# Feed-forward weights of the first row loaded in finer pieces, and the second row's statistics moved from block 3 to block 1

## The edit

The first gate/up half comes in three pieces (128, 128 and 256 columns of each contraction half) instead of two (128 and 384). The first half of the down weight comes as two transfers of two blocks each, the second half as one of four. Part numbers are then: 0 and 1 columns 0 to 127, 2 and 3 columns 128 to 255, 4 and 5 columns 256 to 511, 6 down blocks 0 and 1, 7 down blocks 2 and 3, 8 down blocks 4 to 7, 9 and 10 columns 512 to 1023. Parts 2 and 3 together and part 6 get semaphores of their own; SP issues parts 2, 3, 6, then 4, 5, 7, 8, and the second half (9 and 10) after part 5 is split. ScalarE and VectorE split part 6 ahead of block 0's SiLU and product, parts 4 and 5 at block 0, 7 at block 1, 9 and 10 at block 2, 8 at block 3. TensorE waits for each contraction half's part by itself: block 1 for 2 and 3, block 2 for 4 and 5, block 4 for 9 and 10; down 0 for 6, down 2 for 7, down 4 for 8. In the first row the next row's statistics move to block 1 and normalising to block 3, as in later rows.

```diff
-    rest = half - LEAD
+    rest = half - 2 * LEAD
...
-    pieces.append([(wgu_v[:, c, :, 0:LEAD], (c * 2 * LEAD, 2 * LEAD, 2),
-                    [gate_up_cols(w, 0, LEAD, c) for w in wgu_s]) for c in range(DC)]
-                  + [(wgu_v[:, c, :, LEAD:half], (DC * 2 * LEAD + c * 2 * rest, 2 * rest, 2),
-                      [gate_up_cols(w, LEAD, rest, c) for w in wgu_s]) for c in range(DC)])
-    pieces.append([(wd_v[:, i:i + FC // 2, :], (i * D, FC // 2 * D, FC // 2),
-                    [w[:, i:i + FC // 2, :] for w in wd_s]) for i in (0, FC // 2)])
+    pieces.append([(wgu_v[:, c, :, i * LEAD:(i + 1) * LEAD], ((i * DC + c) * 2 * LEAD, 2 * LEAD, 2),
+                    [gate_up_cols(w, i * LEAD, LEAD, c) for w in wgu_s]) for i in range(2) for c in range(DC)]
+                  + [(wgu_v[:, c, :, 2 * LEAD:half], (DC * 4 * LEAD + c * 2 * rest, 2 * rest, 2),
+                      [gate_up_cols(w, 2 * LEAD, rest, c) for w in wgu_s]) for c in range(DC)])
+    pieces.append([(wd_v[:, i:i + n, :], (i * D, n * D, n),
+                    [w[:, i:i + n, :] for w in wd_s]) for i, n in ((0, 2), (2, 2), (4, 4))])
...
-    SPLIT_ORDER = (0, 1, 2, 3, 4, 5, 6, 7)
+    COLS_FROM = {1: 2, 2: 4, FC // 2: 9}
+    DOWN_FIRST = 3 * DC
+    SPLIT_ORDER = (0, 1, 2, 3, 6, 4, 5, 7, 9, 10, 8)
...
-        order = {(0, 0): 5, (0, 1): 6, (0, 2): 7, (1, 2): 8, (1, 4): 9, (1, 6): 10, (1, 7): 11,
+        order = {(0, 0): (4, 5), (0, 1): (7,), (0, 2): (9, 10), (0, 3): (8,),
...
-        load_piece(0, skip=LEAD_PARTS)
-        load_piece(1)
+        for src, at, _ in pieces[0][LEAD_PARTS:2 * LEAD_PARTS]:
+            sp.dma_start(raw_view(0, at), src).then_inc(second_in, 16)
+        src, at, _ = pieces[1][0]
+        sp.dma_start(raw_view(1, at), src).then_inc(down_first_in, 16)
+        load_piece(0, skip=2 * LEAD_PARTS)
+        load_piece(1, skip=1)
...
-        sp.wait_ge(part_split, split_at(3))
+        sp.wait_ge(part_split, split_at(5))
...
         high(2, 3)
+        high(DOWN_FIRST)
         gate_part(0, 0)
-        high(4)
...
-            if c == (1 if b else 3):
+            if c == 1:
                 mean_and_variance(b + 1)
-            elif c == (3 if b else 4):
+            elif c == 3:
                 normalise(b + 1)
...
         low(2, 3)
+        low(DOWN_FIRST)
         hid_part(0, 0)
-        low(4)
...
-            if first and c in (1, FC // 2):
-                pe.wait_ge(part_split, split_at({1: 3, FC // 2: 7}[c]))
             for k in range(DC):
+                if first and c in COLS_FROM:
+                    pe.wait_ge(part_split, split_at(COLS_FROM[c] + k))
...
-            if first and c in (0, FC // 2):
-                pe.wait_ge(part_split, split_at(4 if c == 0 else 5))
+            if first and c in (0, 2, FC // 2):
+                pe.wait_ge(part_split, split_at({0: DOWN_FIRST, 2: 7, FC // 2: 8}[c]))
```

More of the change, by code:

```diff
@@ L427, in build @@
     x_in, lead_in, clock_tile = sem("x_in"), sem("lead_in"), sem("clock_tile")
+    second_in, down_first_in = sem("second_in"), sem("down_first_in")
     ident_loaded, const_in = sem("ident_loaded"), sem("const_in")
@@ L505, in parts_at @@
     def parts_at(b, c):
-        order = {(0, 0): 5, (0, 1): 6, (0, 2): 7, (1, 2): 8, (1, 4): 9, (1, 6): 10, (1, 7): 11,
-                 (2, 2): 12, (2, 4): 13, (2, 6): 14, (2, 7): 15, (3, 0): 16, (3, 1): 17}
-        return (order[b, c],) if (b, c) in order else ()
+        order = {(0, 0): (4, 5), (0, 1): (7,), (0, 2): (9, 10), (0, 3): (8,),
+                 (1, 2): (11,), (1, 4): (12,), (1, 6): (13,), (1, 7): (14,),
+                 (2, 2): (15,), (2, 4): (16,), (2, 6): (17,), (2, 7): (18,), (3, 0): (19,), (3, 1): (20,)}
+        return order.get((b, c), ())
     def split_at(n):
@@ L526, in parts, with landed @@
                 n += 1
-    def landed(eng, k, lead=False):
-        if lead:
+    def landed(eng, n, k):
+        if n < LEAD_PARTS:
             eng.wait_ge(lead_in, 16 * LEAD_PARTS)
[L532 to L536, removed]
+        elif n < 2 * LEAD_PARTS:
+            eng.wait_ge(second_in, 16 * LEAD_PARTS)
+        elif n == DOWN_FIRST:
+            eng.wait_ge(down_first_in, 16)
+        else:
+            loaded, start = (raw_in, 0) if k < FFN_PIECES else (attn_in, FFN_PIECES)
+            apart = (2 * LEAD_PARTS, 1)
+            eng.wait_ge(loaded[k % RAW_SLOTS], 16 * sum(
+                len(pieces[i]) - (apart[i] if i < 2 else 0)
+                for i in range(start, k + 1) if i % RAW_SLOTS == k % RAW_SLOTS))
     def turned_back(i, t, q):
@@ L746, in high @@
                 if n in which:
-                    landed(act, k, n < LEAD_PARTS)
+                    landed(act, n, k)
                     nc.scalar.activation(hi, raw_view(k, at), ACT.Copy).then_inc(part_hi, 1)
```

## The computation

```
xn = _layernorm(x, axis=-1)
s = _L0_attn_ref(xn, Wq, bq, Wk, bk, Wv, bv, Wo, bo, gamma, beta)
gate, up = split(xn @ w_gate_up.T)
g = _silu((silu(gate) * up) @ w_down.T)
return x + s * g
```

## Baseline

| | |
|---|---|
| median of three runs | 619.94 us (619.69, 619.94, 621.44) |
| the profiled execution | 620.45 us |
| span in the profile, first to last instruction | 618.6 us |
| mean granted TensorE clock | 0.995 |
| busy: TensorE, VectorE, ScalarE, GpSimd | 603.6, 477.8, 429.9, 295.5 us |

### Profiler output for the unedited kernel

The page is one execution under the profiler, slowest core; times in us unless marked ns, Lnnn a source line. Parts: engine busy times, 40 slices in busy tenths (PEclk is TensorE's granted clock), DMA queues, the critical chain, the costliest instruction groups (busy, mean ns, idle before and its releaser), DMA issues.

```text
span 618.6 us, 10684 instructions
## 1 busy us (share of the span) xinstructions
PE 603.6 (98%) x3366; PEld 524.4 (85%) x3366; DVE 477.8 (77%) x1126; ACT 429.9 (69%) x1025; POOL 295.5 (48%) x238
## 2 busy tenths in 40 slices
PE   8999999999899999999999999999999999999995
PEld 5888888888787888898989888888889888888984
DVE  7645555533888787887898788889877988998897
ACT  5434444534888787776987787688787777968853
POOL 1000000000046755554689755448985735569882
PEclk9999999999899999999999999999999999999999
DMA  8700131020488889978396977858699786667941
GB/s 271 249 4 34 69 102 68 1 68 1 121 225 232 233 248 257 245 194 222 118 259 206 249 242 208 243 150 228 198 246 277 186 246 153 189 187 222 296 130 34
DMA packets 66758, 110.01 MB, mean 178 GB/s; under 512 B 7312, under 2 KB 44816, under 8 KB 64656
## 3 DMA queue, kind: packets, MB, share of 16 engines
q1 hardware_dynamic: 66128, 108.89, 62.4%
q10 hardware_dynamic: 576, 0.46, 0.2%
HBM read 64.69 MB, written 44.63 MB: 177 GB/s over the span
## 4 chain that ended last, share of the span: by engine, by line
PE 87%; DVE 5%; ACT 3%; issue 1%; POOL 1%; DMA 1%; SPq 1%; POOLq 0%; DVEq 0%; ACTq 0%
PE bank L1141 35%; PE down_ps L1141 16%; PE down_ps L1302 13%; PE down_ps L1201 7%; PE bank L1170 7%; PE bank L1168 7%; PE bank L1252 2%; ACT probs L828 2%; DMA raw<-in_wd 1%; POOL pT_lo L695 1%; DVE res L997 1%; DVE xn_b L977 1%; DVE probs L1051 1%; DVE probs L1074 1%; DVE cT_lo L1107 0%
## 5 line engine op out<-in xcount | busy, mean ns | idle before, releaser
L695 POOL TENSOR_TENSOR pT_lo<-probs,pT_hi 128x512 fp32r<-128x512 f32 x150 | 191.5, 1298 | 75.1 <-ACT pT_hi L838 74.3
L828 ACT ACTIVATE probs<-probs,least 128x384 f32<-128x384 f32 (+3 forms) x240 | 132.3, 554 | 33.3 <-DVE least L1051 32.7
L722 POOL TENSOR_TENSOR probs<-probs,inv 128x512 f32<-128x512 f32 (+1 forms) x30 | 44.0, 1468 | 146.0 <-DVE inv L1060 146.0
L838 ACT ACTIVATE pT_hi<-probs 128x512 fp32r<-128x512 f32 x150 | 90.3, 626 | 11.9 <-PE down_ps L1141 6.6
L1074 DVE STREAM_TRANSPOSE probs<-probs 128x2048 f32<-128x2048 f32 (+3 forms) x60 | 89.7, 1494 | 2.6 <-ACT probs L828 1.8
L1051 DVE CUSTOM_DVE_ANT_1 probs<-bank,mask 128x256 f32<-128x256 f32 (+2 forms) x180 | 69.7, 418 | 15.2 <-PE bank L1141 9.8
L1302 PE MATMUL down_ps<-wo_lo,cT_hi 128*128 128x256 f32 x248 | 71.1, 287 | 1.5 <-DVE cT_lo L1107 1.5
L1302 PE MATMUL down_ps<-wo_hi,cT_lo 128*128 128x256 f32 x248 | 69.7, 281 | 0.0
L1302 PE MATMUL down_ps<-wo_hi,cT_hi 128*128 128x256 f32 x248 | 69.6, 281 | 0.0
L1141 PE MATMUL bank<-kT_lo,qT_hi 128*128 128x384 f32 (+2 forms) x192 | 66.5, 346 | 1.7 <-DVE least L1051 1.7
L1141 PE MATMUL down_ps<-pT_lo,v_hi 128*128 128x512 f32 x160 | 64.9, 406 | 1.3 <-POOL pT_lo L695 1.3
(11 more groups left out here) (164 smaller groups left out, 1501.1 us busy)
## 6 DMA issues: line engine op xcount, KB each, us to landing
p_scratch<-probs SPq DMA_DIRECT2D x15, 1024.0 KB, 4.4
probs<-p_scratch SPq DMA_DIRECT2D x60, 256.0 KB, 4.9
p_scratch<-probs SPq DMA_DIRECT2D x15, 768.0 KB, 5.3
probs<-p_scratch SPq DMA_DIRECT2D x60, 192.0 KB, 4.4
inv_b<-i_scratch SPq DMA_DIRECT2D x32, 256.0 KB, 5.1
p_scratch<-probs SPq DMA_DIRECT2D x15, 512.0 KB, 3.1
probs<-p_scratch SPq DMA_DIRECT2D x60, 128.0 KB, 4.7
p_scratch<-probs SPq DMA_DIRECT2D x15, 256.0 KB, 4.7
```

The costliest lines, as they stand in the source:

```text
L695: nc.gpsimd.tensor_tensor(lo[:].rearrange("p (a n) -> p a n", a=BLOCKS), turned(n, t, j), f32(hi[:]).rearrange("p (a n) -> p a n", a=BLOCK ...
L722: nc.gpsimd.tensor_tensor(p, p, factor, ALU.mult).then_inc(probs_made, 1)
L828: nc.scalar.activation(p, p, ACT.Exp, bias=least[:, u, g:g + 1], scale=-1.0, accum_out=total[:, n * T + t, g:g + 1]).then_inc(exp_done, 1)
L838: nc.scalar.activation(hi[:].rearrange("p (a n) -> p a n", a=BLOCKS), turned(n, t, j), ACT.Copy).then_inc(probsT_hi, 1)
```

## Timing with the edit

The edit hardly moved the run time (-0.24%).

The changed kernel takes 619.59 us (median of 22 runs, 618.39 to 621.19) against 621.17 for the kernel before (22 runs): ratio 0.9976, interval 0.9967 to 0.9986, that is 0.9 to 2.1 us less. The 619.94 from which the forecast was taken was the median of three runs only; with 22 runs the kernel before stands 1.2 us higher. Timed again beside later experiments it takes 619.44 against 620.57, ratio 0.9980 (0.9966 to 0.9994). The profiled execution takes 619.68 us, with a span of 617.9.

The account below looks back on a forecast made before the run. TensorE, busy 603.6 us, was taken as the bound, leaving only its waits to win. Two stalls, -0.57 and -0.41, gave -0.98 us from 619.94, so 618.96, range 617.7 to 620.4.

Parts of the forecast that it names:

- The first stall: At block 1's gate/up matmuls TensorE waits for a split weight; the change was to remove the 0.57 us lost.
- The wait by halves: TensorE's added waits for each half of columns at the gate/up blocks; put at nothing.
- The second stall: First down matmul waits for the split hidden block; forecast to start at 14.53, with 0.41 us in the sum.
- The late half: Second gate/up weight half, issued about 15.6 after part 5; forecast to land at 20 to 21 and cost nothing.
- The bound of 0.57 us: Upper bound for the second gate/up half: 6.65 us from issue to use gives 22.25 and costs 0.57 us.
- The walk: VectorE's queue followed through blocks 1 to 4 by instruction pitches, against TensorE's old times less 0.98; no stall forecast.
- VectorE takes some back: Rival: VectorE's queued work doesn't overlap or hand-overs cost more; third down loses 0.3 to 0.6 us; chance 0.15.
- the slack of 0.37: VectorE's margin in us before the third down needs its low hidden part, ended at 26.74; the tightest point.
- The finer transfers slow the stream: Rival: early small transfers run at 171 GB/s, the second gate/up half lands at 23.7, end 621.0; chance 0.05.
- A clock that doesn't fall: Rival: TensorE's clock fall at 160 to 165 us, in attention, is missed; up to 1.7 us more, 617.3; chance 0.08.

Follow-up runs that it names:

- the down part whole: Changed kernel with the first four down-weight blocks in one transfer and one part again (1024 columns); median 619.59 us, ratio 0.9983 to the kernel before.
- the idle places filled: Kernel before with 7 extra matmuls on TensorE where it waits for VectorE at the start of attention; median 620.76 us, ratio 0.9984 to the kernel before.

## Review

### Why the prediction was right or wrong

The forecast was 618.96 from a gain of 0.98 us; 619.59 was measured, with a gain of 0.9 to 2.1 us. The mechanism of the two stalls is right, and the total came out in part by luck: two terms are off in opposite directions, and the starting point, 619.94 from three runs, was 1.2 us below the 621.17 of 22 runs.

**The first stall was mis-sized.** "The 0.57 us go" was taken from the one trace at hand, in which the coarse pieces were copied at 9.46. In three other traces with those pieces they were copied at 10.26, 10.26 and 10.59, the waits were 1.09, 1.18 and 1.24 us in place of 0.41, and the first down came 0.65 to 0.85 us later after the first gate/up. Against the 5.78 to 5.80 of all traces with the fine pieces, the two stalls were worth 0.96 us in the favourable execution and 1.6 to 1.8 in the others. The place and the mechanism were right: 5.77 was forecast (14.53 - 8.76), and making the pieces coarse again brings a loss of 0.84 back. The term is one of waiting for a transfer, and that wait differed from run to run here, while the nine traces with the fine pieces repeat the first down to within 0.02 us. The wait by halves, an edit that the sum put at nothing, is worth nothing beside the fine pieces, which are both split by 10.93, ahead of block 1 at 11.98; with coarse pieces it kept the loss at block 1 down to 0.19.

**The second stall** went as forecast, but credit was given to the wrong edit in part: the down part's place mattered, its cut did not.

**The late half was the step that failed.** "It lands at 20 to 21" missed: the copies began at 21.6 to 23.0. The issue time (15.6 forecast, 15.96 and 15.85 seen) and the clearing of the queue (near 16) were right. The mis-sized term is the time from issue to landing, 4.4 to 5.4 us in the forecast: it was 5.6 with the third row's tokens held back and 5.8 to 7.0 beside them. What the step left out is that the queue, which had run empty, started again only 1.2 us after the issue (15.96, and bytes from 17.2), and that the third row's tokens, issued right behind, share the rate. The bound of 0.57 us for it was too small too: 0.97 was lost in the profiled execution. The price itself held. The walk put the limit at 21.68, that is 12.92 us after the first gate/up; at 12.5 to 12.7 the stage took 143.46 to 143.50, which is the forecast's 144.44 - 0.98, and at 13.24, 13.35 and 13.89 it took 0.3, 0.4 and 1.0 more: one for one from the limit on. At 12.94, with the down part whole, down 3 came on time; the 0.2 us of that stage were lost elsewhere, at the start of the third row, where it was twice 4.3 us from one down to the next in place of 4.22.

**The rivals.** *VectorE takes some back* did not happen: with the half in time no wait for a low hidden part is left near 27, so the slack of 0.37 was enough, as the pitches said. *The finer transfers slow the stream*: its limit and price decided, but not its cause. The stream did slow a little: from 5 to 10 us the changed kernel moved 256 GB/s (238 to 261 in all eight traces with the pieces of the change), the kernel before 295 (264 to 295 in four). From 10 to 15 it moved 345, against 350, and the queue was empty by 16. The half was issued when the walk said, at 15.96 less the 0.33 of the later start, so the lost rate did not hold it up. The rule of the Trainium skill, DMA: Bandwidth & Descriptors, section Bandwidth, to make a transfer 1 MiB or more, cost far less here than the 7.9 us that the prediction estimated from that page: pieces of 128 to 512 KB were queued one behind the other, and their rate fell by a tenth or so for 5 us. *A clock that doesn't fall* is what made the profiled pair differ: 1.7 us of full clock were missing in the earlier trace rows and none here, and the fall cost 1.1 us up to the first value weight. But the second trace of the kernel before had no fall there either, so one pair of traces says nothing of how often.

**The clock's share** stays open. The changed kernel had a low mean clock in 7 of 34 runs and the kernel before in 37 of 88; but the kernel before with the idle places filled still had it in 4 of 12, and the changed kernel with part of the change undone in 1 to 4 of 12. A fall at that idle place was shown once, in one trace: TensorE had been idle for 0.47 and for 1.21 us there, and from 163 to 165 us it ran at a granted clock of 0.50, 1.2 of 2.4 GHz. Five other traces have the same two idle stretches (0.46 to 0.47 and 1.19 to 1.20) and no fall. That the change makes it rarer was not shown. Nor is the clock all that scatters: in the 13 traces without that fall the first value weight comes 10.51 to 10.54 us after the last down, filled or not, but from the last down to the end of the span they take 463.8 to 466.3 us, with no fall of the clock up to 608 us. That scatter is larger than the change, and its cause stays open.

### What to carry to other kernels

Price a wait for a transfer from several executions: the one trace at hand may hold its smallest value, while the steps between engines repeated to within 0.02 us here (first down at 5.78 to 5.80). When a load is made to wait for a later event, ask what the transfer queue does meanwhile. Here the queue ran empty and took 1.2 us to start again, and what was issued behind the late load shared the rate; issuing the half whose buffer is already free brought 0.6 to 0.7 us beyond the change (medians of different comparisons). Moving work out of the way of a stall and cutting the loads finer belonged together here: each alone made the stage longer (146.32 and 146.79 us).

### What the runs showed of the hardware that was not expected

With the transfers at rest, the first bytes came 1.2 us after SP had begun to issue (issued at 15.96, nothing moved from 16 to 17 us, bytes from 17.2 in the changed kernel), and one megabyte then needed until 22.98 beside half a megabyte of other data, 7.0 us from its issue; alone it needed 5.6.

The start of the first gate/up moved between 8.76 and 9.52 us from execution to execution, with the landing of the first tokens; 8.94 and 9.52 stand in two kernels that do not differ up to there. The same 384-column pieces, issued at the same time, were copied between 9.46 and 10.59.
